# Sharing out the maxima items of head group 0 before and inside the feed-forward steps

## What was changed

Of the 163 items 80 now run in front of step 0, and none between steps 1 and 2. The other 83 are shared out evenly over the 36 steps from step 2 on, two or three to a step. The point at which the sync engine handles the third turn is derived from the new positions.

```diff
@@ -137,16 +137,16 @@
 
 
 
-FFN_BEFORE = 12
-EARLY_ITEMS = last_block(0, NC - 2) + 1
+FFN_BEFORE = 0
+EARLY_ITEMS = 80
 FFN_ITEMS = last_block(0, NC - 1) + 1
-PER_STEP = 2
+IN_STEPS = 36
 
 
 def step_items(step):
 
-    n = EARLY_ITEMS + PER_STEP * (step - 2)
-    return min(n, FFN_ITEMS), min(n + PER_STEP, FFN_ITEMS)
+    spread = FFN_ITEMS - EARLY_ITEMS
+    return tuple(min(EARLY_ITEMS + spread * max(k, 0) // IN_STEPS, FFN_ITEMS) for k in (step - 2, step - 1))
 
 
 def item_bank(n):
@@ -190,6 +190,9 @@
 
 
 SHARE = unit_shares()
+
+
+THIRD_TURN = next(s for s in range(2, MT) if turn_at(0, 2) in range(*step_items(s))) + 2
 
 
 PIECES = [(c, 0, CW) for c in range(NC - 1)] + [(NC - 1, 0, CW // 2), (NC - 1, CW // 2, CW)]
@@ -1127,7 +1130,7 @@
 
     def sp(self, sp, slot_x, slot_y, third_maxima, second_stacks):
         for s in range(self.STEPS):
-            if s == self.EARLY + TURN_LAG:
+            if s == THIRD_TURN:
                 third_maxima()
             if s == MT:
                 sp.wait_ge(self.u3_mm, MT)
```

## The computation

```python
# x: 2048 x 128, 16 heads of width 8, 8 experts with a hidden width of 512
xn = layernorm(x)
s  = causal_attention(xn, w_qkv) @ w_o.T            # softmax(q k / sqrt(8)) v
sel, rw = top2_routing(xn @ gate_w.T)
f  = sum_e wte[:, e] * ((silu(xn @ w1[e].T) * (xn @ w3[e].T)) @ w2[e].T)
out = x + s * silu(f)
```

## Baseline

| what | before |
|---|---|
| median of 3 runs | 641.85 us (641.63 to 643.32) |
| profiled execution | 644.67 us, span 642.8 us |
| TensorE (PE) busy | 600.0 us, 93% |
| VectorE (DVE) busy | 474.5 us, 74% |
| ScalarE (ACT) busy | 354.1 us, 55% |
| GpSimd (POOL) busy | 140.8 us, 22% |
| TensorE granted clock, 40 to 100 us | 0.50 |
| TensorE granted clock, 100 to 120 us | 0.87 |
| TensorE granted clock, 120 to 220 us | 1.00 |
| TensorE busy, 120 to 200 us | 80.00 of 80 us |

### One profiled run, no edit

The page is one execution under the profiler, slowest core; times in us unless marked ns, Lnnn a source line. Parts: engine busy times, 40 slices in busy tenths (PEclk is TensorE's granted clock), DMA queues, the critical chain, the costliest instruction groups (busy, mean ns, idle before and its releaser), DMA issues.

```text
span 642.8 us, 10662 instructions
## 1 busy us (share of the span) xinstructions
PE 600.0 (93%) x3763; PEld 277.8 (43%) x3763; DVE 474.5 (74%) x1194; ACT 354.1 (55%) x471; POOL 140.8 (22%) x204
## 2 busy tenths in 40 slices
PE   3939969999999989999999999999999999989996
PEld 2712125788888853333343333233423233322443
DVE  7589957776666417888887888888788878865673
ACT  2420052334344457667666666667666766765762
POOL 5337797000000000161443000100000007210110
PEclk9765557999999999999999999999999999997998
DMA  8459610111111132211122101011000002002010
GB/s 244 140 184 319 200 49 13 34 43 42 38 40 40 38 101 91 67 43 59 48 88 65 39 2 41 33 42 50 17 5 17 3 0 74 1 7 52 6 45 17
DMA packets 38333, 39.22 MB, mean 61 GB/s; under 512 B 4314, under 2 KB 31130, under 8 KB 38090
## 3 DMA queue, kind: packets, MB, share of 16 engines
q1 hardware_dynamic: 29498, 27.78, 14.3%
q10 hardware_dynamic: 6736, 6.56, 3.4%
q0 software_dynamic: 2048, 4.20, 2.5%
HBM read 23.58 MB, written 14.84 MB: 60 GB/s over the span
## 4 chain that ended last, share of the span: by engine, by line
PE 80%; DVE 10%; POOL 4%; issue 3%; ACT 2%; DMA 1%; DVEq 0%; SPq 0%
PE psO L808 19%; PE psM L751 18%; PE psS L779 17%; PE psO L1197 6%; POOL slot_x L1038 4%; PE psS L1152 4%; PE psS L1154 3%; PE psS L1153 3%; PE psM L1184 3%; DVE junk L666 2%; PE psS L760 2%; DVE rest L1368 2%; DVE mpart L663 1%; PE psM L706 1%; DVE W L1384 1%
## 5 line engine op out<-in xcount | busy, mean ns | idle before, releaser
L585 ACT ACTIVATE probs<-psS 128x1024 f32<-128x1024 f32 (+1 forms) x288 | 265.7, 975 | 124.2 <-PE psS L779 78.0
L663 DVE TENSOR_REDUCE mpart<-psM 128x1 f32<-128x512 f32 x384 | 243.8, 684 | 33.6 <-PE psM L751 31.5
L751 PE MATMUL psM<-K,Q 72*128 72x512 bf16 (+3 forms) x640 | 212.0, 378 | 16.3 <-DVE mpart L666 8.0
L779 PE MATMUL psS<-Q,K 75*128 75x512 bf16 (+3 forms) x640 | 169.9, 351 | 2.3 <-ACT probs L585 1.3
L808 PE MATMUL psO<-probs,VA 128*16 128x512 f32 (+3 forms) x1280 | 140.8, 521 | 0.3 <-ACT probs L585 0.3
L666 DVE CUSTOM_DVE_ANT_0 junk<-psM,causal 128x128 bf16<-128x128 f32 (+3 forms) x256 | 112.4, 487 | 32.5 <-PE psM L751 31.8
L751 PEld LDWEIGHTS psM<-K,Q 72*128 72x128 bf16 x640 | 55.3, 98 | 168.3 <-DVE mpart L663 80.6
L779 PEld LDWEIGHTS psS<-Q,K 75*128 75x128 bf16 x640 | 59.9, 98 | 62.4 <-ACT probs L585 14.6
L475 POOL CAST msplit<-mfull 128x16 bf16<-128x16 f32 x16 | 3.1, 196 | 260.3 <-DVE mfull L672 260.3
L1238 ACT ACTIVATE probs<-psS 128x512 f32<-128x512 f32 x39 | 23.3, 598 | 63.0 <-PE psS L1154 63.0
L808 PEld LDWEIGHTS psO<-probs,VA 128*16 128x16 f32 x1280 | 24.1, 95 | 52.1 <-issue 46.2
(11 more groups left out here) (162 smaller groups left out, 540.7 us busy)
## 6 DMA issues: line engine op xcount, KB each, us to landing
K<-kparts SPq DMA_DIRECT2D x16, 288.0 KB
Q<-qparts SPq DMA_DIRECT2D x16, 288.0 KB
attn_raw<-xnT SPq DMA_DIRECT2D x12, 256.0 KB, 2.4
slot_x<-zeros SPq DMA_DIRECT2D x1, 2496.0 KB, 12.2
ff_xg<-slot_x SPq DMA_DIRECT2D x39, 64.0 KB, 1.9
slot_y<-ff_y SPq DMA_DIRECT2D x39, 64.0 KB, 1.5
W<-w1T ACTq DMA_DIRECT2D x1, 2048.0 KB, 17.3
W<-w3T ACTq DMA_DIRECT2D x1, 2048.0 KB, 12.3
```

Source lines behind the costliest of these rows:

```text
L585: nc.scalar.activation(probs[:, q % 2, 2 * p:2 * p + heads, :], psS[:, 2 * p:2 * p + heads, :], ACT.Exp, scale=SCALE).then_inc(s_exp, 1)
L663: nc.vector.tensor_reduce(out=mpart[:, h, i, c:c + 1], in_=bank, axis=AX.X, op=ALU.max).then_inc(m_red, 1)
L751: nc.tensor.matmul(bank[:, 0:w], Q[b][0:SK, i // TC, h, i % TC * P:(i % TC + 1) * P], K[b][0:SK, c, h, 0:w], start=True, stop=True).then_i ...
L779: last = nc.tensor.matmul(bank[:, at + off:at + off + w], K[b][0:SKM, k // TC, h, k % TC * P:(k % TC + 1) * P], Q[b][0:SKM, c, h, first:CW ...
```

## A guess before measuring

The prediction took the scatters to set the pace up to the first feed-forward step and TensorE, with no idle time, inside the steps; 9.7 us lost less 6.2 us gained made 3.5 us slower, 645.3 us, range 641.0 to 648.5.

## Measured

Slower: a run takes 1.4% more time than it did.

| | before | after |
|---|---|---|
| median | 642.59 us (641.63 to 644.77, 4 runs) | 651.08 us (650.96 to 652.56, 4 runs) |
| profiled execution | 644.67 us, span 642.8 us | 651.09 us, span 649.3 us |
| first exponential of attention starts | 235.11 us | 247.00 us |
| from there to the end of the span | 407.7 us | 402.3 us |

The kernel became slower: the ratio is 1.0135, with a 95% interval of 1.0102 to 1.0168. The feed-forward part ends 11.9 us later in the profiled execution (247.00 less 235.11), and what follows it takes 5.4 us less, which leaves 6.5 us in the span. So there are three things to explain: a head start that was lost, a longer run of steps, and a shorter rest.

What follows compares the result with a forecast made beforehand.

Steps and rivals of the forecast that it cites:

- The scatters set the start of step 0, so six items fewer in front of it gain nothing.: In front of step 0: scattered rows, reloaded at 88.64 us, set its start; six fewer maxima items start nothing sooner.
- Without the twelve items between, step 2 starts about 5.6 us earlier, and the clock rises sooner.: Between steps 1 and 2: step 2 starts at about 95.7 us, gaining 5.6 us, plus 0.6 us from the clock.
- This gain of 6.2 us is kept to the end.: From step 2 on: the gain of 6.2 us, earlier start and clock together, counts in full in the final time.
- A third item in a step waits for a bank, and eleven steps lose 0.85 us each, 9.3 us.: Inside the steps: the third item waits for VectorE's first reduction, delaying the psO product; eleven steps cost 9.3 us.
- Three late steps that had no items cost 0.4 us.: In the late steps: three that had no items now carry some, which costs 0.4 us.
- Nothing was counted behind the steps.: Behind the steps: the prediction has no term there; its sum is only 9.7 us lost less 6.2 us gained.

## Review

### Why the prediction was wrong

It forecast 645.3 us, with 648.5 as the upper bound; measured were 651.08 us. The direction held, and the size missed: one step failed, one term was too small, and two stretches at half clock that the prediction did not count took, by luck, 5.4 us off the miss.

- **The scatters set the start of step 0, so six items fewer in front of it gain nothing.** Right: step 0 starts at 90.58 us, 90.51 before.
- **Without the twelve items between, step 2 starts about 5.6 us earlier, and the clock rises sooner.** Right as far as it went: step 2 started 6.1 us earlier (95.18 against 101.29 us; the gap of 0.71 us did not stay), the granted clock was 1.00 from 98 us on, where the kernel before still had 0.50 from 100 to 105 us, and the first psO product came 6.84 us earlier.
- **This gain of 6.2 us is kept to the end.** This is the step that failed. The earlier steps brought VectorE's routing-weight arithmetic from 109.37 to 102.37 us, into the stretch in which GpSimd splits the expert weights. Its first operation, a maximum of two tensors in SBUF, took 5.99 us instead of 0.28; TensorE stood idle for 4.92 us behind it, and worked at half clock after that (0.53 granted from 110 to 115 us). By step 5, with its third item, the head start was gone. That the held-up arithmetic is the cause is shown: with only that arithmetic moved to steps 16 and 19, the psO product of step 4 starts at 104.27 instead of 110.03 us, that of step 7 at 115.88 instead of 122.79 us, and attention at 241.55 instead of 247.00 us (0.6 us of each, as step 0 happened to start earlier in that execution). That it is GpSimd's queue which holds the operation up is read from their overlap in three traces; no run took that queue's work away and left the arithmetic in its place.
- **A third item in a step waits for a bank, and eleven steps lose 0.85 us each, 9.3 us.** Right in kind, too small in size: with 91 items in front, so that every step has two, the way from the psO product of step 7 to the last one shrinks from 121.80 to 110.29 us, 11.5 us for the ten steps with a third item that lie there, or 1.15 us each. The steps themselves are 0.93 us longer than those with two (4.36 against 3.43 us); the rest lies in their neighbours. The third matmul does wait for a bank (0.57 us, for the first reduction), but that is not the whole cost: with the third matmul put behind the psO product 7.0 of the 11.5 us remain, as the item then holds up the next step's products and VectorE's copy.
- **Three late steps that had no items cost 0.4 us.** About right: with two items to every step, the same way takes 110.29 us, 109.83 in the kernel before.
- **Nothing was counted behind the steps.** There the forecast missed 5.4 us to the other side: two stretches at half clock in the profiled execution of the kernel before, one near 580 us that cost 4.6 us and one in the last products that cost 0.9 us, are absent after the change. This gain is luck: no step of the prediction led to it, and without it the miss would have been larger. The executions of the kernel before spread from 638.99 to 644.93 us, and the profiled one, 644.67 us, lies at the upper end. Their mean granted clock goes with the time: it is 0.944 in those of 638.99 to 639.41 us and 0.929 to 0.932 in those of 642.74 to 644.93 us. So the spread goes with the clock; that it is these stretches that come and go is not shown, since only one of them has a profile.

In the profiled executions the sum is: 0.1 us of lead at step 7, where 7.0 us stand with the arithmetic moved (115.88 against 122.87 us; 0.6 us of it the earlier start); 11.5 us lost to third items and 0.5 us to the other added items, which makes the 11.9 us at the start of attention; 5.4 us won back behind it; 6.5 us in the span. (Between the medians it is 8.5 us, as the profiled execution of the kernel before lies 2.1 us above its median.) The main cause of the measured 8.5 us is thus the third item in eleven of the steps, of which ten cost 11.5 us by the run without third items, together with the loss of the head start, over 6 us, to one VectorE operation that was held up for 5.99 us beside GpSimd's queue; with only one of the two undone the kernel takes 640.73 us (no third items) or 647.14 us (arithmetic moved), and with both 632.93 us, against 640.33 us of the kernel before.

### What to carry to other kernels

When a stage starts earlier, look at everything that rides along in it on the other engines, and at what it will now overlap: small VectorE work that was free behind GpSimd can stand in front of TensorE. When work is shared out over pipeline steps with two buffers, a fractional share just above the number of buffers means that some steps take one more than there are buffers; two to a step cost next to nothing here (seven items, 0.5 us), a third item 1.15 us a step. Compare a late milestone of both traces besides the end: stretches at half clock that only the kernel before had, worth about 5 us, hid almost half of the 11.9 us lost up to attention.

### What the runs showed of the hardware

A VectorE operation with both inputs in SBUF took 5.99 us in the changed kernel, 6.14 us with the third matmul put behind the psO product and 6.94 us with two items to every step, while GpSimd worked through its queue without a gap (subtractions of about 1.26 us, then four copies). It ended at 108.36, 108.10 and 108.08 us, in each about 0.25 us before the last of these copies; outside that stretch it takes 0.28 us. A VectorE operation with one input in PSUM kept its time beside the same queue: the gating product took 0.68 us at 104.00 us in the run with the arithmetic moved, and 0.68 us where GpSimd was idle. The Trainium skill, page "SBUF — State Buffer", section "Who interferes with whom", says that a VectorE instruction with two SBUF inputs contends with a GpSimd instruction that reads SBUF. The trace agrees: 5.99 us beside GpSimd's queue, 0.28 us without it; no run here removes GpSimd's work alone. The same page of the Trainium skill, in "Summary: rules for kernel authors", lets the second of the two to issue block until the first finishes. Here the operation lasted from 102.37 to 108.36 us, over four GpSimd subtractions and most of four copies, and the measurement decides.

In the changed kernel the granted clock fell to 1.2 GHz while TensorE stood idle for 4.92 us from 105 us on: 1.00 until 107 us, 0.50 from 108 to 114 us. After the late wait of 1.6 us, which all six profiled executions have (1.59 us before the change, 1.60 us in the others), it fell in three: to 0.50 from 580 to 585 us in the kernel before and in the one with two items to every step, and to 0.67, a mean of both levels, from 580 to 585 us in the one with the third matmul behind the psO product. It stayed at 1.00 in the changed kernel, the one with the arithmetic moved and the one with both edits. What decides that was not tested.
